# Side products in the score tiles' three PSUM banks, and a fourth bank for the max tiles, in a one-core attention block

## The chip, the core and the metric

The kernel runs on one core of a Trainium2 chip. The metric is the time of one execution on the device, in microseconds (us). The engines are TensorE (PE in the profile; PEld is its weight load), VectorE (DVE), ScalarE (ACT), GpSimd (POOL) and SyncE, whose queue SPq issues every DMA. Each engine works through its own list of instructions in order and waits on semaphores. TensorE writes its results to PSUM, which has eight banks of 128 partitions x 512 fp32 numbers here; only DVE and ACT read it in this kernel.

## The reference

The input is x of 8 batches x 512 tokens x 128 channels, all fp32, with 16 heads of 8 channels:

```
xn  = layernorm(x)
y   = x + attention(xn) + ffn(xn)
attention: xa = layernorm(xn) * ln_g + ln_b
           q, k, v = xa @ w_qkv + b_qkv                (16 heads, hd = 8)
           s = q k^T / sqrt(8) + rel_bias[i - j]       (512 x 512 per head)
           softmax(s) v, heads joined, @ w_out + b_out
ffn:       xr, xk = mixes of xn and xn shifted by one token (mu_r, mu_k)
           sigmoid(xr W_r^T) * (relu(xk W_k^T)^2 W_v^T)
```

## The kernel before

**Tiles.** For each batch there are 16 heads x 4 blocks of 128 rows. A head's scores are made twice. A *max tile* (`max_tile_of`, line 499) is 128 queries x 512 keys; DVE reduces it to the negated row maximum (`reduce_tile`, line 736, which increments `rows_maxed`). A *score tile* (`score_tile_of`, line 513) is 128 keys x 512 queries with the maximum already subtracted through two extra rows of the operands; ACT takes its exponential (`exp_tile`, line 583, which increments `probs_ready`). Four score tiles are the 4 heads of a group for one block of keys; `av` (line 525) multiplies them with V into `av_ps`. The profile shows each `av` as 8 matmuls.

**Steps.** A batch is 16 steps (`STEPS`). In each step i runs from 0 to 3, and TensorE issues, in this order written out by hand: a max tile six steps ahead (`LEAD`), score tile (s, i), then the `av` of the step before if i equals `AV_AFTER` (2 in batches 0 and 7, 1 in the six between), then a *side product* if the table `PLAN` has one at this place. ACT and DVE follow the same order of s and i, each with its own part. The kinds are "first" (batch 0), "middle" (a hardware loop over batches 1 to 6) and "last" (batch 7).

**Side products.** There are 18 for each batch: transposes of the normalised input (`xaT`, `xnT`), the projections `q`, `k`, `v`, `r`, `kf`, `kv`, `out`, the transposes of the attention output (`o0` to `o3`, `onT`) and of the row maxima (`m0` to `m3`). An `m` product waits until DVE has reduced all 16 maxima of its group. ACT then copies it (line 649) and DVE, after one more reduction, subtracts (line 753, which increments `m_low`); two DMAs bring the two rows to the score operand. An `o` product is read by DVE (lines 760 and 765), `out` by DVE, the others by ACT after the exponential of the same place. "prev", "this" and "next" in `PLAN` say which batch a product belongs to; batch 0 has no "prev" ones and batch 7 no "next" ones.

**Banks.** `max_ps` has three banks, `sc_ps` three, `av_ps` one and `sh_ps` one. Max tile and score tile n use bank n mod 3 (the last tile of a batch uses bank 1). Each waits until the tile that had its bank has been read. All side products share `sh_ps`: `take_bank` waits until the reader of the side product before has finished.

Of the kernel before, what the change touches and what calls it, by code (L numbers as in the profile page):

```python
# [7 lines left out]
B, T, C, H, HD = 8, 512, 128, 16, 8  # L8
P = 128
TB = T // P  # L10
# [51 lines left out]
def bank(tile):  # L62


    return 1 if tile == 4 * STEPS - 1 else tile % 3


def since_bank(tile):

    back = 1  # L70
    while bank((tile - back) % (4 * STEPS)) != bank(tile):
        back += 1
    return back
# [8 lines left out]
def build(nc, x, weights, cols, rows, rel_in, k_rel, ident, out, scratch, rel_scratch):  # L82
# [4 lines left out]
    with ctx:  # L87
# [315 lines left out]
        def _(pe):  # L403
            last_use = []

            def take_bank(name, b):

                if last_use:
                    before, of = last_use
                    count = of + 1  # L410
                    if before[0] == "m":
# [10 lines left out]
                last_use[:] = name, b  # L422

            def transposes(src, made, ready=None, base=0):
                for j in range(TB):
                    if ready is not None:
                        pe.wait_ge(ready, base + j + 1)
                    last = nc.tensor.transpose(sh_ps[:, j * P:(j + 1) * P], src[:, j * P:(j + 1) * P], idf[:, :])  # L428
                last.then_inc(made, 1)

            def by_token(lhs, w, made):
                for j in range(TB):
                    last = nc.tensor.matmul(sh_ps[:, j * P:(j + 1) * P], lhs[:, j * P:(j + 1) * P],  # L433
                                            w_sb[:, w, :], start=True, stop=True)
                last.then_inc(made, 1)

            def by_channel(w, rhs, made):
                nc.tensor.matmul(sh_ps[:, :], w_sb[:, w, :], rhs[:, :], start=True, stop=True).then_inc(made, 1)  # L438
# [3 lines left out]
            def use(name, b):  # L442

                take_bank(name, b)
                if name == "xnT":
                    transposes(xn_tok[:, :, :].rearrange(flat), xnT_made, xn_ready, 4 * b)
                elif name == "xaT":
                    transposes(xa_tok[:, :, :].rearrange(flat), xaT_made, xa_ready, 4 * b)
                elif name == "q":
                    pe.wait_ge(xaT_ready, b + 1)  # L450
                    by_channel(W_Q, xaT, q_made)
                elif name == "k":
                    by_channel(W_K, xaT, k_made)
                elif name == "v":
                    by_token(xaT, W_V, v_made)
                elif name == "r":
                    pe.wait_ge(xr_ready, b + 1)
                    by_token(xrT, W_R, r_made)
                elif name == "kf":
                    pe.wait_ge(xk_ready, b + 1)  # L460
                    by_channel(W_KF, xkT, kf_made)
                elif name == "kv":
                    pe.wait_ge(kact_ready, b + 1)
                    by_token(kact, W_VF, kv_made)
                elif name[0] == "m":
# [12 lines left out]

            def max_tile_of(tile, b):
# [15 lines left out]
                free = n - since_bank(tile) + 1  # L495
# [6 lines left out]
            def score_tile_of(s, b, i):  # L502

                g, kt = s // 4, s % 4
                n = b * 4 * STEPS + 4 * s + i
# [521 lines left out]
```

## Time and profile before

| | |
|---|---|
| time, three runs | 494.6 us median (491.32 to 495.07) |
| profiled execution | 494.74 us, span 493.0 us |
| PE / DVE / ACT / POOL busy | 438.0 / 364.6 / 334.3 / 169.6 us |
| PE idle-before of the max tiles' weight loads, put down to DVE | 122.7 us, 189 times |
| DVE idle, put down to max tiles | 90.5 us, 111 times |
| ACT idle, put down to score tiles | 61.5 us, 95 times |
| granted TensorE clock, mean over the span | 0.991 |

Busy time is the time in which an engine has an instruction under way. TensorE's matmuls overlap and their ends are modelled, so that its starts say more than its busy time. "Idle before" a weight load is counted on the weight-load row alone: the matmul row can be busy meanwhile. The timeline's rows merge instructions of one kind that follow each other: "x4" with 2.07 us are four exponentials, the first of which takes 0.60 us and each further one 0.49 more.

### The profile page before, as it was taken

To read this page: it belongs to the slowest core of one execution; us is meant where nothing else is said; L and a number is where in the kernel's file an instruction comes from. 1 tells how busy PE (TensorE), PEld (TensorE's weight loads), DVE (VectorE), ACT (ScalarE), POOL (GpSimd) and SP (SyncE) were. 2 spreads that over 40 slices of the span, in tenths; PEclk is the share of its full clock that TensorE was granted. 3 is DMA by queue.
4 is the path that set the end of the run, shared out by engine and by line. 5 is a ranking of instruction groups with operands and counts; after the bars stand their busy time and mean duration, and the time that the engine had idled before them with its cause. 6 is when DMAs were issued, how large, how long until landed. Compare 5 with 4: busy or idle time off the path is not lost.

```text
span 493.0 us, 9653 instructions
## 1 busy us (share of the span) xinstructions
PE 438.0 (89%) x2620; PEld 186.2 (38%) x2620; DVE 364.6 (74%) x714; ACT 334.3 (68%) x651; POOL 169.6 (34%) x284
## 2 busy tenths in 40 slices
PE   5752799999999999999999999999999999999984
PEld 3421433433443334433443444333443344333322
DVE  5943568787778877897779777887789778898701
ACT  2200267777777876788777877787678877777781
POOL 3540352354415360536235441536053623300000
PEclk9999999999999999999999999999999999999996
DMA  7444204111331114111411133011411141110000
GB/s 203 138 117 141 87 4 133 60 35 33 105 114 34 35 39 145 33 33 33 149 65 33 33 103 113 33 33 42 142 33 33 33 154 60 33 34 23 3 2 21
DMA packets 21092, 33.28 MB, mean 68 GB/s; under 512 B 2665, under 2 KB 10089, under 8 KB 21075
## 3 DMA queue, kind: packets, MB, share of 16 engines
q1 hardware_dynamic: 21075, 33.07, 21.7%
q8 instruction: 8, 0.13, 0.1%
q14 instruction: 9, 0.07, 0.0%
HBM read 15.83 MB, written 15.47 MB: 63 GB/s over the span
## 4 chain that ended last, share of the span: by engine, by line
PE 68%; DVE 12%; DMA 6%; SPq 5%; issue 4%; ACT 2%; POOL 1%; DVEq 0%; ACTq 0%; POOLq 0%
PE av_ps L525 23%; PE max_ps L499 22%; DVE negmax L736 11%; PE sh_ps L433 7%; PE sh_ps L428 5%; PE sh_ps L438 5%; PE sc_ps L513 4%; DMA scratch<-parts_k 3%; SPq L352 2%; SPq L276 1%; PE sh_ps L468 1%; ACT probs L583 1%; DMA rel_scratch<-rel_parts 1%; SPq L335 1%; DMA K<-scratch 1%
## 5 line engine op out<-in xcount | busy, mean ns | idle before, releaser
L736 DVE TENSOR_REDUCE negmax<-max_ps 128x1 f32<-128x512 f32 x512 | 324.7, 683 | 92.0 <-PE max_ps L499 90.5
L583 ACT ACTIVATE probs<-sc_ps 128x512 f32<-128x512 f32 x512 | 273.4, 603 | 63.3 <-PE sc_ps L513 61.5
L499 PE MATMUL max_ps<-K,Q 48*128 48x512 f32 x512 | 198.3, 469 | 28.2 <-DMA K<-scratch 11.2
L513 PE MATMUL sc_ps<-Q,K 50*128 50x512 f32 x512 | 193.9, 456 | 2.6 <-ACT probs L583 1.8
L499 PEld LDWEIGHTS max_ps<-K,Q 48*128 48x128 f32 x512 | 87.0, 190 | 158.5 <-DVE negmax L736 122.7
L525 PE MATMUL av_ps<-probs,V 128*32 128x512 f32 x1024 | 137.2, 608 | 2.9 <-ACT probs L583 2.9
L513 PEld LDWEIGHTS sc_ps<-Q,K 50*128 50x128 f32 x512 | 84.0, 185 | 13.9 <-ACT probs L583 8.9
L865 POOL TENSOR_TENSOR V<-v_stage,row_sb 128x32 f32<-128x32 f32 x128 | 28.2, 252 | 155.6 <-ACT v_stage L632 78.2
L649 ACT CAST nm_rows<-sh_ps 16x128 fp32r<-16x128 f32 x32 | 8.1, 252 | 39.2 <-PE sh_ps L468 39.2
L525 PEld LDWEIGHTS av_ps<-probs,V 128*32 128x32 f32 x1024 | 20.2, 108 | 36.6 <-ACT probs L583 30.7
L592 ACT COPY o_raw<-av_ps 128x512 f32<-128x512 f32 x32 | 18.8, 588 | 6.3 <-PE av_ps L525 5.5
L760 DVE RECIPROCAL rsum<-sh_ps 128x16 f32<-128x16 f32 x32 | 8.0, 251 | 20.1 <-PE sh_ps L428 20.1
L428 PE MATMUL sh_ps<-idf,o_raw 128*128 128x128 f32 x128 | 20.8, 285 | 2.0 <-ACT o_raw L592 1.2
L438 PE MATMUL sh_ps<-xaT,w_sb 128*128 128x512 f32 x30 | 18.5, 700 | 3.9 <-DVE nm_rows L753 2.9
L428 PEld LDWEIGHTS sh_ps<-idf,o_raw 128*128 128x128 f32 x128 | 13.4, 141 | 17.1 <-issue 11.4
L824 POOL TENSOR_SCALAR res<-res_next 128x512 f32<-128x512 f32 x8 | 5.0, 620 | 41.1 <-issue 41.1
L911 POOL TENSOR_TENSOR ffn<-kv_sb,gate 128x512 f32<-128x512 f32 x8 | 10.2, 1274 | 20.0 <-ACT kv_sb L637 20.0
L880 POOL TENSOR_SCALAR mix_a<-xnT,c_sb 128x512 f32<-128x512 f32 x16 | 11.1, 693 | 14.0 <-ACT xnT L600 12.3
L843 POOL TENSOR_TENSOR xa_tok<-x_less_mean,lny 128x512 f32<-128x512 f32 x7 | 7.3, 1040 | 24.4 <-DVEq L793 22.7
L468 PEld LDWEIGHTS sh_ps<-idf,negmax 128*16 128x16 f32 x32 | 2.8, 87 | 25.5 <-DVE negmax L736 20.1
L627 ACT ACTIVATE relu<-sh_ps 128x512 f32<-128x512 f32 x8 | 4.8, 599 | 9.7 <-PE sh_ps L438 9.7
L468 PE MATMUL sh_ps<-idf,negmax 128*16 128x128 f32 x32 | 8.9, 279 | 2.5 <-DVE negmax L736 2.0
(74 smaller groups left out, 327.2 us busy)
## 6 DMA issues: line engine op xcount, KB each, us to landing
scratch<-parts_q SPq DMA_DIRECT2D x24, 256.0 KB
scratch<-parts_k SPq DMA_DIRECT2D x24, 256.0 KB
Q<-scratch SPq DMA_DIRECT2D x62, 96.0 KB
K<-scratch SPq DMA_DIRECT2D x62, 96.0 KB
out<-y_sb SPq DMA_DIRECT2D x8, 256.0 KB, 4.6
Q<-nm_rows SPq DMA_DIRECT2D x64, 8.0 KB
x_all<-x SPq DMA_DIRECT2D x1, 768.0 KB, 7.9
rel_scratch<-rel_parts SPq DMA_DIRECT2D x3, 256.0 KB
```

What stands on the lines that cost most here:

```text
L428: last = nc.tensor.transpose(sh_ps[:, j * P:(j + 1) * P], src[:, j * P:(j + 1) * P], idf[:, :])
L433: last = nc.tensor.matmul(sh_ps[:, j * P:(j + 1) * P], lhs[:, j * P:(j + 1) * P], w_sb[:, w, :], start=True, stop=True)
L438: nc.tensor.matmul(sh_ps[:, :], w_sb[:, w, :], rhs[:, :], start=True, stop=True).then_inc(made, 1)
L468: nc.tensor.transpose(sh_m, negmax[:, g % 2, :], idf[:, :]).then_inc(m_made, 1)
L499: nc.tensor.matmul(max_ps[:, bank(tile), :], Q[part, head // 2, i * P:(i + 1) * P], K[part, head // 2, :], start=True, stop=True).then_inc ...
L513: nc.tensor.matmul(sc_ps[:, bank(4 * s + i), :], K[part, head // 2, kt * P:(kt + 1) * P], Q[part, head // 2, :], start=True, stop=True).th ...
L525: last = nc.tensor.matmul(av_ps[VW * hg:VW * (hg + 1), :], V[:, kt, 4 * g + hg, :], probs[:, (4 * s + i) % RING, :], start=kt == 0, stop=k ...
L583: nc.scalar.activation(probs[:, (4 * s + i) % RING, :], sc_ps[:, bank(4 * s + i), :], ACT.Exp, scale=SCALE).then_inc(probs_ready, 1)
L592: nc.scalar.copy(o_raw[:, :], av_ps[:, :]).then_inc(o_raw_ready, 1)
L736: nc.vector.tensor_reduce(negmax[:, g % 2, col:col + 1], max_ps[:, bank(tile), :], AX.X, ALU.max, negate=True).then_inc(rows_maxed, 1)
L865: last = nc.gpsimd.tensor_tensor(V[:, j, 4 * g:4 * g + 4, 0:HD], v_stage[:, j, cols_of].rearrange("p (h d) -> p h d", d=HD), row_sb[:, 0, ...
L880: nc.gpsimd.tensor_scalar(mix_a[:, :], xnT[:, 1:], c_sb[:, mu:mu + 1], 0.0, ALU.mult, ALU.add)
```

## The change

The max tiles get four banks and `sh_ps` goes. Score tiles and side products share the three banks of `sc_ps`. `ring_order` lists the 64 score tiles and 18 side products of a middle batch in TensorE's order, and item n gets bank n mod 3. 82 items leave a remainder of 1, so that the last score tile is moved to bank 1. The same table holds for batches 0 and 7, where some items are left out. Before each item TensorE waits (`take`) until the item that had its bank last has been read: for a score tile its exponential, for a side product its reader. A max tile now waits for the reduction of the tile four before it, where it was three. The order of instructions on each engine, the computation and the DMAs stay as they are.

```
+MAX_BANKS = 4
+SC_BANKS = 3
+def ring_order():
+    order = []
+    for s in range(STEPS):
+        for i in range(4):
+            order.append((s, i))
+            use = PLAN.get(s, [None] * 3)[i] if i < 3 else None
+            if use is not None:
+                order.append(use)
+    return order
+RING_ORDER = ring_order()
+REL_BANK = 1
+SC_BANK = {(u if isinstance(u[0], int) else u[0]): n % SC_BANKS for n, u in enumerate(RING_ORDER)}
+if len(RING_ORDER) % SC_BANKS == 1:
+    SC_BANK[STEPS - 1, 3] = 1
...
 def bank(tile):
-    return 1 if tile == 4 * STEPS - 1 else tile % 3
+    return tile % MAX_BANKS
...
-        max_ps = ctx.enter_context(nc.psum_tensor("max_ps", [P, 3, T], fp32))
-        sc_ps = ctx.enter_context(nc.psum_tensor("sc_ps", [P, 3, T], fp32))
+        max_ps = ctx.enter_context(nc.psum_tensor("max_ps", [P, MAX_BANKS, T], fp32))
+        sc_ps = ctx.enter_context(nc.psum_tensor("sc_ps", [P, SC_BANKS, T], fp32))
...
-        sh_ps = ctx.enter_context(nc.psum_tensor("sh_ps", [P, T], fp32))
...
-            last_use = []
-            def take_bank(name, b):
-                if last_use:
-                    before, of = last_use
+            holders = {}
+            def take(item, b):
+                at = SC_BANK[item]
+                if at in holders:
+                    before, of = holders[at]
                     count = of + 1
-                    if before[0] == "m":
+                    if isinstance(before, tuple):
+                        done, count = probs_ready, of * 4 * STEPS + 4 * before[0] + before[1] + 1
+                    elif before == "rel":
+                        done = rel_full_ready
+                    elif before[0] == "m":
                         done, count = m_low, 4 * of + int(before[1]) + 1
...
                     pe.wait_ge(done, count)
-                last_use[:] = name, b
+                holders[at] = item, b
...
-                free = n - since_bank(tile) + 1
+                free = n - MAX_BANKS + 1
                 if positive(free):
                     pe.wait_ge(rows_maxed, free)
...
-                free = n - since_bank(4 * s + i) + 1
-                if positive(free):
-                    pe.wait_ge(probs_ready, free)
+                take((s, i), b)
```

TensorE's order of work is the same in both; the waits differ. In the two places below a row is an instruction with the semaphores that it waits for, and "..." stands for the sequencer's register arithmetic.

TensorE, middle loop, steps 6 and 7, from the product `m2` (reads `negmax`) to the next `av`. Before:

```order
L468 MATMUL sh_ps<-idf,negmax 16x128 [waits rows_maxed]
L499 MATMUL max_ps<-K,Q 128x512 [waits rows_maxed]
L513 MATMUL sc_ps<-Q,K 128x512 [waits probs_ready]
...
L499 MATMUL max_ps<-K,Q 128x512 [waits rows_maxed]
L513 MATMUL sc_ps<-Q,K 128x512 [waits probs_ready]
...
L499 MATMUL max_ps<-K,Q 128x512 [waits rows_maxed]
L513 MATMUL sc_ps<-Q,K 128x512 [waits probs_ready]
...
L499 MATMUL max_ps<-K,Q 128x512 [waits rows_maxed]
L513 MATMUL sc_ps<-Q,K 128x512 [waits probs_ready]
L525 MATMUL av_ps<-probs,V 32x512 [waits probs_ready]
```

After the change:

```order
L501 REGISTER_ALU [waits probs_ready]
L502 MATMUL sc_ps<-idf,negmax 16x128 [waits rows_maxed]
...
L533 MATMUL max_ps<-K,Q 128x512 [waits rows_maxed]
L544 MATMUL sc_ps<-Q,K 128x512 [waits th_ready]
L533 MATMUL max_ps<-K,Q 128x512 [waits rows_maxed]
L544 MATMUL sc_ps<-Q,K 128x512 [waits probs_ready]
...
L533 MATMUL max_ps<-K,Q 128x512 [waits rows_maxed]
...
L544 MATMUL sc_ps<-Q,K 128x512 [waits m_low]
...
L533 MATMUL max_ps<-K,Q 128x512 [waits rows_maxed]
L544 MATMUL sc_ps<-Q,K 128x512 [waits probs_ready]
L556 MATMUL av_ps<-probs,V 32x512 [waits probs_ready]
```

The third score tile behind `m2` waited for an exponential and now waits for `m_low`, the end of DVE's read of `m2`; the first one waits for `th_ready`, ACT's read of `r`.

TensorE, middle loop, step 13, the product `o2` (reads `o_raw`). Before:

```order
L499 MATMUL max_ps<-K,Q 128x512 [waits rows_maxed]
L513 MATMUL sc_ps<-Q,K 128x512 [waits probs_ready]
...
L499 MATMUL max_ps<-K,Q 128x512 [waits rows_maxed]
L513 MATMUL sc_ps<-Q,K 128x512 [waits probs_ready]
...
L499 MATMUL max_ps<-K,Q 128x512 [waits rows_maxed]
L513 MATMUL sc_ps<-Q,K 128x512 [waits probs_ready]
...
L428 MATMUL sh_ps<-idf,o_raw 128x128 [waits o_raw_ready,m_low]
L428 MATMUL sh_ps<-idf,o_raw 128x128 x3
...
L499 MATMUL max_ps<-K,Q 128x512 [waits rows_maxed]
L513 MATMUL sc_ps<-Q,K 128x512 [waits probs_ready]
L525 MATMUL av_ps<-probs,V 32x512 [waits o_raw_ready,v_ready,probs_ready]
```

After the change:

```order
L533 MATMUL max_ps<-K,Q 128x512 [waits rows_maxed]
L544 MATMUL sc_ps<-Q,K 128x512 [waits probs_ready]
...
L533 MATMUL max_ps<-K,Q 128x512 [waits rows_maxed]
L544 MATMUL sc_ps<-Q,K 128x512 [waits probs_ready]
...
L533 MATMUL max_ps<-K,Q 128x512 [waits rows_maxed]
L544 MATMUL sc_ps<-Q,K 128x512 [waits probs_ready]
L462 MATMUL sc_ps<-idf,o_raw 128x128 [waits o_raw_ready,probs_ready]
L462 MATMUL sc_ps<-idf,o_raw 128x128 x3
...
L533 MATMUL max_ps<-K,Q 128x512 [waits rows_maxed]
L544 MATMUL sc_ps<-Q,K 128x512 [waits probs_ready]
L556 MATMUL av_ps<-probs,V 32x512 [waits o_raw_ready,v_ready,probs_ready]
```

`o2` waited for `m_low`, the reader of the side product before it (`m3`), and now waits for `probs_ready`: the exponential of the score tile three items back.

## Rows read from the trace of the kernel before

**Rows 1.** The page's costliest groups: busy and mean ns, then idle time and its releaser.

```profile
L736 DVE TENSOR_REDUCE negmax<-max_ps 128x1 f32<-128x512 f32 x512 | 324.7, 683 | 92.0 <-PE max_ps L499 90.5
...
L499 PEld LDWEIGHTS max_ps<-K,Q 48*128 48x128 f32 x512 | 87.0, 190 | 158.5 <-DVE negmax L736 122.7
```

**Rows 2.** Busy time in us of one stretch: the 16 steps of one batch.

```profile
core 0: us, PE busy (x) PEld busy (x) DVE busy (x) ACT busy (x) POOL busy (x), PEclk, DMA share, GB/s
216.35:269.91 53.56, 51.34 (x328) 21.71 (x326) 43.22 (x78) 41.42 (x82) 21.54 (x35) 1.00 0.20 65
```

**Rows 3.** Timeline, 262.6 to 267.3 us: start, us, engine, line, op, tile, count, idle and releaser.

```profile
262.60 0.49 PE L513 MATMUL sc_ps<-Q,K 50*128 50x512 f32 x1
...
263.16 2.07 ACT L583 ACTIVATE probs<-sc_ps 128x512 f32<-128x512 f32 x4 [0.63 <-PE sc_ps L513]
...
263.87 0.50 PE L499 MATMUL max_ps<-K,Q 48*128 48x512 f32 x1 [0.16 <-DVE negmax L736]
...
264.31 1.06 PE L525 MATMUL av_ps<-probs,V 128*32 128x512 f32 x8
...
265.31 0.49 PE L513 MATMUL sc_ps<-Q,K 50*128 50x512 f32 x1
...
265.92 2.07 ACT L583 ACTIVATE probs<-sc_ps 128x512 f32<-128x512 f32 x4
266.19 0.66 PE L428 MATMUL sh_ps<-idf,o_raw 128*128 128x128 f32 x4
...
267.21 1.06 PE L525 MATMUL av_ps<-probs,V 128*32 128x512 f32 x8
```

**Rows 4.** Timeline, step 4's first tiles and the product `onT`, columns as in Rows 3.

```profile
235.47 1.08 ACT L583 ACTIVATE probs<-sc_ps 128x512 f32<-128x512 f32 x2 [0.70 <-PE sc_ps L513]
...
235.80 0.44 PE L428 MATMUL sh_ps<-idf,o_n 128*128 128x128 f32 x2
```

**Rows 5.** Timeline, the product `kv` of step 10.

```profile
256.44 1.71 ACT L583 ACTIVATE probs<-sc_ps 128x512 f32<-128x512 f32 x3 [0.73 <-PE sc_ps L513]
...
257.17 1.05 PE L433 MATMUL sh_ps<-w_sb,kact 128*128 128x128 f32 x7
```

**Rows 6.** Timeline, the border between two batches: step 0 and its product `xaT`.

```profile
220.82 1.57 ACT L583 ACTIVATE probs<-sc_ps 128x512 f32<-128x512 f32 x3 [0.63 <-PE sc_ps L513]
...
221.42 0.66 PE L428 MATMUL sh_ps<-idf,xa_tok 128*128 128x128 f32 x4
```

**Rows 7.** Timeline, the product `m2` and what reads it.

```profile
245.24 0.28 PE L468 MATMUL sh_ps<-idf,negmax 128*16 128x128 f32 x1
...
245.45 0.49 PE L513 MATMUL sc_ps<-Q,K 50*128 50x512 f32 x1
245.63 0.26 ACT L649 CAST nm_rows<-sh_ps 16x128 fp32r<-16x128 f32 x1 [0.63 <-PE sh_ps L468]
...
245.97 0.69 DVE L736 TENSOR_REDUCE negmax<-max_ps 128x1 f32<-128x512 f32 x1 [0.94 <-PE max_ps L499]
...
246.02 0.39 PE L499 MATMUL max_ps<-K,Q 48*128 48x512 f32 x1
246.58 0.27 DVE L753 TENSOR_TENSOR nm_rows<-sh_ps,nm_rows 16x128 fp32r<-16x128 f32 x1
246.72 0.50 PE L499 MATMUL max_ps<-K,Q 48*128 48x512 f32 x1 [0.32 <-DVE negmax L736]
...
247.16 1.06 PE L525 MATMUL av_ps<-probs,V 128*32 128x512 f32 x8
```

**Rows 8.** Timeline, the product `k` behind `m1`.

```profile
231.54 0.40 PE L499 MATMUL max_ps<-K,Q 48*128 48x512 f32 x1
232.11 0.27 DVE L753 TENSOR_TENSOR nm_rows<-sh_ps,nm_rows 16x128 fp32r<-16x128 f32 x1
...
232.43 1.12 PE L438 MATMUL sh_ps<-xaT,w_sb 128*128 128x512 f32 x2 [0.50 <-DVE nm_rows L753]
```

**Rows 9.** Timeline, products that wait for their bank: `m3` of batch 0, `o0` of batch 7.

```profile
98.17 0.28 PE L468 MATMUL sh_ps<-idf,negmax 128*16 128x128 f32 x1 [0.24 <-ACT kv_sb L637]
...
451.19 0.66 PE L428 MATMUL sh_ps<-idf,o_raw 128*128 128x128 f32 x4 [0.35 <-DVE y_sb L745]
```

More of the change, by code:

```diff
@@ L59, in plan, with holders_after @@
     return None if use is None or use[1] == {"first": "prev", "middle": None, "last": "next"}[kind] else use
-def bank(tile):
-    return 1 if tile == 4 * STEPS - 1 else tile % 3
[L68 to L73, printed above, removed]
+MAX_BANKS = 4
[14 more added lines that the diff above has]
+    SC_BANK[STEPS - 1, 3] = 1
+BACK = {"prev": -1, "this": 0, "next": 1}
+def holders_after(b):
+    last = {}
+    for u in RING_ORDER:
+        if isinstance(u[0], int):
+            last[SC_BANK[u]] = u, b
+        else:
+            last[SC_BANK[u[0]]] = u[0], b + BACK[u[1]]
+    return last
+def bank(tile):
+    return tile % MAX_BANKS
 def rows_of(head, count):
@@ L421, in take_bank, with transposes @@
                     pe.wait_ge(done, count)
-                last_use[:] = name, b
-            def transposes(src, made, ready=None, base=0):
+                holders[at] = item, b
+            def transposes(name, src, made, ready=None, base=0):
                 for j in range(TB):
@@ L434, in by_token, with by_channel @@
                                             w_sb[:, w, :], start=True, stop=True)
                 last.then_inc(made, 1)
-            def by_channel(w, rhs, made):
-                nc.tensor.matmul(sh_ps[:, :], w_sb[:, w, :], rhs[:, :], start=True, stop=True).then_inc(made, 1)
+            def by_channel(name, w, rhs, made):
+                nc.tensor.matmul(sh(name), w_sb[:, w, :], rhs[:, :], start=True, stop=True).then_inc(made, 1)
             flat = "p j c -> p (j c)"
             def use(name, b):
-                take_bank(name, b)
+                take(name, b)
@@ L532, in _ @@
             pe.wait_ge(rel_loaded, 16)
-            nc.tensor.matmul(sc_ps[:, 1, :], rel_sb[:, 0:P], rel_sb[:, P:], start=True, stop=True).then_inc(rel_made, 1)
+            nc.tensor.matmul(sc_ps[:, REL_BANK, :], rel_sb[:, 0:P], rel_sb[:, P:], start=True, stop=True).then_inc(rel_made, 1)
+            holders[REL_BANK] = "rel", 0
             use("xaT", 0)
@@ L536, in _ @@
             use("q", 0)
-            nc.tensor.matmul(sc_ps[:, 0, :], w_sb[:, W_K, :], xaT[:, :], start=True, stop=True).then_inc(k_made, 1)
+            use("k", 0)
             for name in ("xnT", "v", "r", "kf"):
@@ L550, in body @@
                 of = {"prev": b - 1, "this": b, "next": b + 1}
-                last_use[:] = ("kv" if kind == "first" else "m0"), b
+                if kind != "first":
+                    holders.update(holders_after(b - 1))
                 for s in range(STEPS):
@@ L582, in exp_tile @@
                 act.wait_ge(score_tile, n + 1)
-                nc.scalar.activation(probs[:, (4 * s + i) % RING, :], sc_ps[:, bank(4 * s + i), :], ACT.Exp,
+                nc.scalar.activation(probs[:, (4 * s + i) % RING, :], sc_ps[:, SC_BANK[s, i], :], ACT.Exp,
                                      scale=SCALE).then_inc(probs_ready, 1)
@@ L604, in read_out @@
                         act.wait_ge(v_made, b)
-                    ins, done = nc.scalar.activation(xaT[:, :], sh_ps[:, :], ACT.Identity, bias=c_sb[:, C_B:C_B + 1],
+                    ins, done = nc.scalar.activation(xaT[:, :], sh(name), ACT.Identity, bias=c_sb[:, C_B:C_B + 1],
                                                      scale=c_sb[:, C_G:C_G + 1]), xaT_ready
@@ L612, in read_out @@
                         act.wait_ge(parts_ready[n], b)
-                        ins, done = nc.scalar.activation(full[n][:, :], product_of(n, b), ACT.Identity, bias=bias), full_ready[n]
+                        ins, done = nc.scalar.activation(full[n][:, :], sh(name), ACT.Identity, bias=bias), full_ready[n]
                     else:
-                        ins, done = nc.scalar.activation(parts[n][:, 0, :], product_of(n, b), ACT.Identity,
+                        ins, done = nc.scalar.activation(parts[n][:, 0, :], sh(name), ACT.Identity,
                                                          bias=bias), high_ready[n]
@@ L626, in read_out @@
                         act.wait_ge(kact_ready, b)
-                    ins, done = nc.scalar.activation(relu[:, :], sh_ps[:, :], ACT.Relu), relu_ready
+                    ins, done = nc.scalar.activation(relu[:, :], sh(name), ACT.Relu), relu_ready
                 elif name == "v":
@@ L648, in read_out @@
                         act.wait_ge(m_loaded[(g + 2) % 4], 32 * (before + 1))
-                    ins, done = nc.scalar.copy(nm_rows[:, g % 2, 0, :], sh_m), m_high
+                    ins, done = nc.scalar.copy(nm_rows[:, g % 2, 0, :], sh_m(name)), m_high
                 else:
```

68 lines of the change are left out of this document (35 added, 33 removed).

## The prediction

> **What bounds the kernel now.** I read the page first, then one batch in the timeline. The page's groups seem to say that TensorE waits for DVE: the weight loads of the max tiles stood idle for 122.7 us behind reductions, and DVE was idle for 90.5 us behind max tiles [rows 1]. That would make a fourth max bank worth much. But a weight load's idle time runs on while matmuls are under way. In the 16 steps of one batch, 53.56 us long, PE is busy for 51.34, DVE for 43.22 and ACT for 41.42 [rows 2]. So the order of TensorE's starts has to be read, and what ended the last wait before each.
>
> Call the four tile pairs of a step of the middle loop A and B (i = 2 and 3, right behind an `av`), C and D (i = 0 and 1 of the next step, ahead of the next `av`). Take the step without a side product [rows 3]. Score A starts at 262.60. Its exponential starts at 263.16. Four exponentials take 2.07 us there and two take 1.08 [rows 4], so the first ends 0.60 after its start and each further one 0.49 later; B's ends at 263.16 + 1.09 = 264.25. The `av` waits for just that one and starts at 264.31, 0.06 later; the next A follows at 265.31. The max tile of D did wait for DVE, until 263.87 [rows 3], but `av` could not have started before 264.31 in any case. The `m2` step shows the same: D's max tile waits until 246.72, A's score starts at 245.45, and `av` starts 1.71 us behind it at 247.16, as in the plain step (264.31 - 262.60 = 1.71) [rows 3, 7]. The wait for DVE lies under the wait for ACT.
>
> Steps with a side product at i = 0 are full on TensorE: A at 265.31, `o2` at 266.19, `av` at 267.21, though B's exponential had ended at 265.92 + 1.09 = 267.01 [rows 3]. There each delay on TensorE is paid at once.
>
> **The change, part by part.**
>
> *The fourth max bank.* It removes waits that are covered. The cover is the exponential of B. I put the gain at 0. One exception is `kv`, behind a step in which a wait for DVE pushed B's tile: it starts at 257.17 and could now start once A's exponential is read, 256.44 + 0.60 + 0.06 = 257.10 [rows 5], so 0.07 us. DVE's other work doesn't shrink.
>
> *A side product at i = 0 behind `av`.* TensorE's order is A, B, C, product, D. With three banks the product takes A's bank and must wait for A's exponential; before, only for the reader of a product several us back. Two forms:
> - `onT`, `r`, `o3`: A's exponential starts at 235.47, ends 0.60 later, plus 0.06 is 236.13, against the start at 235.80: **+0.33** [rows 4]. Three of them: 0.99 us.
> - `o2`, `o1`, `out`: ACT first copies `av_ps`, A's exponential starts at 265.92, so 266.58 against 266.19: **+0.39** [rows 3]. Three of them: 1.17 us.
> - `kv` and `v` follow steps that are already late: 0.
> Nothing covers this: `av` stays 1.02 us behind the start of `o2` (267.21 - 266.19), which gives 267.60, later than B's exponential at 267.01 plus 0.06 [rows 3]. What queues behind a waiting product is D's max and score tile and the `av`; behind that, every engine.
>
> *The border of two batches.* The last score tile of a batch is moved to bank 1, where `xaT` is too. So `xaT` waits for B's exponential, not A's: 220.82 + 1.09 + 0.06 = 221.97 against 221.42 [rows 6]: **+0.55**.
>
> *The `m` products.* Behind `m2` TensorE issues A, B, C, D. Score C takes `m2`'s bank and now waits for `m_low`. That is a long way round: A's max tile, its reduction from 245.97, the subtraction 246.58 to 246.85 [rows 7]. `k` shows what such a wait costs in release: subtraction over at 232.11 + 0.27 = 232.38, start at 232.43, 0.05 [rows 8]. So score C starts at 246.90, where the pair C started at 246.02 before. A to C is two pairs in 0.57 us, so D is 0.29 behind C, and `av` is 0.44 behind D (247.16 - 246.72): 247.63 against 247.16 [rows 7], **+0.47**. It holds for `m0`, `m2` and `m3`: 1.41 us. Behind `m1` the product `k` already waits for `m_low`; score C, which was ready at 231.54, now waits for it too and `k` comes one pair later [rows 8]: +0.29. The `m` product's own wait for its group's maxima is unchanged, and its DMAs leave at the same distance from it.
>
> *Other waits.* Score tiles three items behind the remaining products find them read, because a second of `av` or of product work lies between; this I put at 0, with 0.2 each for six of them as the upper end (1.2 us).
>
> *Sum for a middle batch:* 0.99 + 1.17 + 0.55 + 1.41 + 0.29 - 0.07 = **4.34 us**. Bounds: below, only the waits behind `m` and at the border (1.41 + 0.29 + 0.55 = 2.25); above, 4.34 + 1.2 = 5.5. Since every term is read from starts a few hundred ns apart, I take 4.34. Six batches: 26.0 us.
>
> *Batches 0 and 7.* Their `av` stands behind A (i = 2). Its microsecond lies between an `m` or an i = 0 product and the tile that would wait, so these costs vanish. But items left out of the table leave eight score tiles whose bank was used two tiles back. Each may be an exponential's spacing later, 0.49 at most [rows 3, 4]; I take 0.4, so 3.2. Against that, products no longer wait for each other: 0.35 at `o0`, 0.24 at `m3` and about as much at `m2` of batch 0 [rows 9], together 0.8. Net +2.4; bounds -0.8 and +4. The opening stretch, up to the first max tile, waits for DMAs behind the q and k parts; the order of its products changes little and I put it at 0.
>
> *Total:* 494.74 (the profiled execution, 0.1 above the median of 494.6) + 26.0 + 2.4 = **523 us**.
>
> **The rivals.**
>
> *A, faster: the fourth bank and the rotation pay.* Mechanism: the idle time of the weight loads [rows 1] counts in full where D's max tile waits, six times in a batch at 0.3 [rows 7], plus the 0.50 of `k` behind `m1` [rows 8], while the products' new waits are covered. Gain 6 x 0.3 + 0.5 = 2.3 a batch, 14 in all: **481**. It decides if `av` starts before B's exponential allows; both steps that I read start 0.06 behind it. The Trainium skill speaks for this rival: "Perfetto Trace Analysis", section Matmuls, says that independent groups of matmuls should rotate through the PSUM banks so that ACT or DVE empties one while the next is computed. Side products do rotate after the change and did not before; but their old bank was awaited for long in one place of a middle batch, the 0.50 of `k` [rows 8]. Chance 3%.
>
> *B, no change.* The new waits fall into time that is idle anyway, and of each of the six waits of i = 0 products 0.1 us is left: 0.6 a batch, 3.6 in all, **498**. Against it: steps with i = 0 products have no idle time. Chance 5%.
>
> *C, half.* The i = 0 products cost nothing because the reads shift ahead as TensorE falls behind; only `m`, `k` and the border remain, 2.25 a batch: 494.7 + 13.5 = **508** (510 with the end batches). Chance 12%.
>
> *D, it spreads.* While score C waits for `m_low`, D's max tile waits behind it in TensorE's list, DVE runs dry (it already stood idle 0.94 there [rows 7]), and the next reads by DVE and ACT come late to the next bank's taker. Upper bound of 5.5 a batch and 1.5 more for six further late reads of 0.25: 7 x 6 + 4 = 46, **541**. Chance 10%.
>
> **The numbers.** The forecast has 70%; its own range is 515 to 532. The range 508 to 541 leaves out A and B and the tails. A change of 1% is about what can be told from none. Faster by over 1%: 3%. Within 1%: 5%. Slower by over 1%: 92%.
>
> **What would show it.** In the new trace, for each middle batch of about 57.9 us: i = 0 products starting 0.06 behind A's exponential's end; `av` about 2.4 us behind its `m` product's start where it was 1.92 (247.16 - 245.24) [rows 7]; `xaT` behind B's exponential; idle time of side products put down to `probs`, and of score tiles put down to `nm_rows`; less idle time of max tiles put down to DVE, with nothing gained. The forecast is wrong if `av` in the plain step comes closer than 1.71 us behind A, or if the steps of `o2` and `onT` keep their length.

## The result and the profile after

The changed kernel takes 525.84 us (median of 4 runs, 525.39 to 526.86), the one before 493.8 in the same comparison; the ratio is 1.0658, 95% interval 1.0611 to 1.0706. The profiled execution has a span of 525.1 us, 32.1 more than before.

First the page's groups of the changed kernel (line, engine, operation, tiles, count, then busy us, mean ns, and idle us before it with its releaser), the ones that answer to [rows 1] and the weight loads of the score tiles:

```profile
L769 DVE TENSOR_REDUCE negmax<-max_ps 128x1 f32<-128x512 f32 x512 | 326.2, 682 | 118.1 <-PE max_ps L533 117.8
...
L533 PEld LDWEIGHTS max_ps<-K,Q 48*128 48x128 f32 x512 | 86.8, 191 | 127.2 <-DVE negmax L769 75.6
L544 PEld LDWEIGHTS sc_ps<-Q,K 50*128 50x128 f32 x512 | 83.2, 186 | 55.7 <-ACT probs L616 22.7
```

The reductions now follow each other no more closely than before, they stand idle longer: 117.8 us behind max tiles, where it was 90.5. The idle time of the max tiles' weight loads that is put down to DVE has fallen from 122.7 to 75.6 us, 47 less, and the kernel is 32 us slower: that idle time was not what set the end. The idle time of the score tiles' weight loads has grown instead, from 13.9 to 55.7 us; the page of the kernel before has it as:

```profile
L513 PEld LDWEIGHTS sc_ps<-Q,K 50*128 50x128 f32 x512 | 84.0, 185 | 13.9 <-ACT probs L583 8.9
```

One batch of 16 steps by stretch, in the columns of [rows 2]:

```profile
core 0: us, PE busy (x) PEld busy (x) DVE busy (x) ACT busy (x) POOL busy (x), PEclk, DMA share, GB/s
229.42:287.49 58.07, 53.95 (x328) 23.16 (x327) 43.57 (x78) 42.28 (x82) 21.56 (x35) 1.00 0.19 60
```

The instructions are the same 328 of PE, 78 of DVE and 82 of ACT as in [rows 2]; the batch is 58.07 us, where that one was 53.56. PE's busy time has grown by 2.6 us without an instruction more. Busy time is not work alone: two score tiles that start right behind each other are one row of 0.73 us (in the rows of e8_after_av2 below), while one that starts apart takes 0.49 us by itself. The start of `xaT` in each batch gives the batch's length more exactly. Timeline, TensorE, columns start, us, engine, line, operation, tiles, count, idle before and its releaser:

```profile
174.12 0.66 PE L462 MATMUL sc_ps<-idf,xa_tok 128*128 128x128 f32 x4 [0.52 <-ACT probs L616]
...
232.20 0.66 PE L462 MATMUL sc_ps<-idf,xa_tok 128*128 128x128 f32 x4 [0.51 <-ACT probs L616]
```

Three middle batches, from 174.12 to the start at 348.32, take 58.07 us each; before, from 168.17 to 328.23, they took 53.35. Six of these differences of 4.72 are 28 us; 1.4 us more lie ahead of the first middle batch's `xaT` (116.04 against 114.68) and 2.5 in what follows the last.

The plain step and the step of `o2`, the places of [rows 3], timeline of the changed kernel:

```profile
276.48 0.49 PE L544 MATMUL sc_ps<-Q,K 50*128 50x512 f32 x1
...
277.04 2.07 ACT L616 ACTIVATE probs<-sc_ps 128x512 f32<-128x512 f32 x4 [0.60 <-PE sc_ps L544]
...
278.17 0.16 PEld L556 LDWEIGHTS av_ps<-probs,V 128*32 128x32 f32 x8 [0.31 <-ACT probs L616]
...
279.17 0.50 PE L544 MATMUL sc_ps<-Q,K 50*128 50x512 f32 x1
...
279.79 1.58 ACT L616 ACTIVATE probs<-sc_ps 128x512 f32<-128x512 f32 x3
280.44 0.42 PEld L462 LDWEIGHTS sc_ps<-idf,o_raw 128*128 128x128 f32 x4 [0.74 <-ACT probs L616]
...
281.46 0.16 PEld L556 LDWEIGHTS av_ps<-probs,V 128*32 128x32 f32 x8 [0.24 <-ACT probs L616]
```

Score A to `av` is 278.17 - 276.48 = 1.69 us with four max banks, 1.71 with three; between these two starts no row waits for DVE any more, and the distance is the same. `o2` starts 280.44 - (279.79 + 0.60) = 0.05 behind the end of A's exponential, the row names ACT's `probs` as what it waited for, and `av` follows it by 1.02 as before. From score A to `o2` it is 1.27 us, where it was 0.88.

`m2`, the place of [rows 7]:

```profile
257.91 0.09 PEld L502 LDWEIGHTS sc_ps<-idf,negmax 128*16 128x16 f32 x1 [0.84 <-DVE negmax L769]
...
258.12 0.50 PE L544 MATMUL sc_ps<-Q,K 50*128 50x512 f32 x1
...
258.65 0.69 DVE L769 TENSOR_REDUCE negmax<-max_ps 128x1 f32<-128x512 f32 x1 [0.94 <-PE max_ps L533]
...
258.70 0.40 PE L533 MATMUL max_ps<-K,Q 48*128 48x512 f32 x1
259.26 0.27 DVE L786 TENSOR_TENSOR nm_rows<-sc_ps,nm_rows 16x128 fp32r<-16x128 f32 x1
...
259.59 0.49 PE L544 MATMUL sc_ps<-Q,K 50*128 50x512 f32 x1 [0.49 <-DVE nm_rows L786]
...
260.24 0.16 PEld L556 LDWEIGHTS av_ps<-probs,V 128*32 128x32 f32 x8 [0.36 <-issue]
```

The third max tile starts at 258.70, and its score tile C at 259.59, behind the subtraction's end at 259.26 + 0.27 = 259.53. `m2` to `av` is 2.33 us, where it was 1.92.

### The profile page after: what moved, and what is told of

Same layout as the page of the kernel before. It is cut to its first block, busy times and chain, and to the rows that moved or that the text cites. A ratio compares the mean times of both kernels' runs of the same rounds, so it can differ in the third digit from the quotient of the medians.

```text
span 525.1 us, 9654 instructions
## 1 busy us (share of the span) xinstructions
PE 459.5 (88%) x2620; PEld 199.5 (38%) x2620; DVE 367.0 (70%) x714; ACT 340.7 (65%) x651; POOL 169.6 (32%) x284
## 4 chain that ended last, share of the span: by engine, by line
PE 75%; ACT 6%; SPq 6%; issue 6%; DMA 3%; DVE 2%; DVEq 1%; ACTq 0%
PE av_ps L556 25%; PE max_ps L533 20%; PE sc_ps L544 10%; PE sc_ps L462 7%; PE sc_ps L467 7%; ACT probs L616 6%; PE sc_ps L472 4%; SPq L381 2%; PE sc_ps L502 1%; SPq L305 1%; DMA scratch<-parts_k 1%; DVE nm_rows L786 1%; DMA rel_scratch<-rel_parts 1%; SPq L357 1%; SPq L364 1%
## 5 line engine op out<-in xcount | busy, mean ns | idle before, releaser
L769 DVE TENSOR_REDUCE negmax<-max_ps 128x1 f32<-128x512 f32 x512 | 326.2, 682 | 118.1 <-PE max_ps L533 117.8
L616 ACT ACTIVATE probs<-sc_ps 128x512 f32<-128x512 f32 x512 | 277.8, 601 | 79.7 <-PE sc_ps L544 77.3
L544 PE MATMUL sc_ps<-Q,K 50*128 50x512 f32 x512 | 199.9, 459 | 16.8 <-DVE nm_rows L786 11.9
L533 PE MATMUL max_ps<-K,Q 48*128 48x512 f32 x512 | 188.4, 459 | 17.4 <-DMA K<-scratch 12.6
L533 PEld LDWEIGHTS max_ps<-K,Q 48*128 48x128 f32 x512 | 86.8, 191 | 127.2 <-DVE negmax L769 75.6
L544 PEld LDWEIGHTS sc_ps<-Q,K 50*128 50x128 f32 x512 | 83.2, 186 | 55.7 <-ACT probs L616 22.7
L682 ACT CAST nm_rows<-sc_ps 16x128 fp32r<-16x128 f32 x32 | 8.0, 251 | 38.3 <-PE sc_ps L502 38.3
L462 PE MATMUL sc_ps<-idf,o_raw 128*128 128x128 f32 x128 | 21.3, 290 | 6.3 <-ACT probs L616 4.2
L793 DVE RECIPROCAL rsum<-sc_ps 128x16 f32<-128x16 f32 x32 | 8.0, 250 | 22.0 <-PE sc_ps L462 22.0
L462 PEld LDWEIGHTS sc_ps<-idf,o_raw 128*128 128x128 f32 x128 | 13.7, 143 | 21.8 <-ACT probs L616 14.7
L472 PE MATMUL sc_ps<-xaT,w_sb 128*128 128x512 f32 x32 | 20.5, 731 | 1.0 <-ACT xaT L638 1.0
L467 PE MATMUL sc_ps<-w_sb,oT 128*128 128x128 f32 x64 | 10.2, 307 | 2.6 <-ACT probs L616 1.9
L467 PE MATMUL sc_ps<-w_sb,kact 128*128 128x128 f32 x64 | 10.2, 307 | 1.5 <-ACT probs L616 1.5
```

What stands on the lines that cost most here:

```text
L462: last = nc.tensor.transpose(sh(name)[:, j * P:(j + 1) * P], src[:, j * P:(j + 1) * P], idf[:, :])
L467: last = nc.tensor.matmul(sh(name)[:, j * P:(j + 1) * P], lhs[:, j * P:(j + 1) * P], w_sb[:, w, :], start=True, stop=True)
L472: nc.tensor.matmul(sh(name), w_sb[:, w, :], rhs[:, :], start=True, stop=True).then_inc(made, 1)
L533: nc.tensor.matmul(max_ps[:, bank(tile), :], Q[part, head // 2, i * P:(i + 1) * P], K[part, head // 2, :], start=True, stop=True).then_inc ...
L544: nc.tensor.matmul(sc_ps[:, SC_BANK[s, i], :], K[part, head // 2, kt * P:(kt + 1) * P], Q[part, head // 2, :], start=True, stop=True).then ...
L616: nc.scalar.activation(probs[:, (4 * s + i) % RING, :], sc_ps[:, SC_BANK[s, i], :], ACT.Exp, scale=SCALE).then_inc(probs_ready, 1)
```

## The experiments

Each kernel is one edit of the changed kernel, or of the one before where the name says so. The table gives each one's median, its ratio to the kernel before from the same comparison, with the 95% interval, and the mean length of a middle batch, from the starts of `xaT` in its own trace.

| kernel | banks: max / score tiles and shared / own | us, median | ratio | middle batch, us |
|---|---|---|---|---|
| before | 3 / 3 scores only / 1 | 493.8 | 1 | 53.35 |
| changed | 4 / 3 / - | 525.84 | 1.0658 (1.0611 to 1.0706) | 58.07 |
| e1_max3 | 3 / 3 / - | 529.25 | 1.0677 (1.0627 to 1.0728) | 58.08 |
| e2_xaT_own | 3 / 3 / `xaT` | 524.56 | 1.0593 (1.0554 to 1.0631) | 57.23 |
| e3_m_own | 3 / 3 / `m0` to `m3` | 511.41 | 1.0332 (1.0298 to 1.0366) | 55.67 |
| e4_i0_own | 3 / 3 / ten at i = 0 | 510.03 | 1.0333 (1.0283 to 1.0383) | 55.65 |
| e5_shared4 | 3 / 4, table / - | 505.71 | 1.0258 (1.0219 to 1.0297) | 53.05 |
| e6_half_reduce_before | as before | 486.76 | 0.9856 (0.9801 to 0.9911) | 52.5 |
| e7_half_reduce_after | as changed | 520.84 | 1.0576 (1.0511 to 1.0641) | 57.0 |
| e8_after_av2 | as changed | 508.91 | 1.0331 (1.0280 to 1.0383) | 55.12 |
| e9_shared4_all | 3 / 4, table / - | 492.71 | 0.9968 (0.9939 to 0.9996) | 53.27 |
| e10_shared4_all_av2 | 3 / 4, table / - | 496.84 | 1.0047 (1.0015 to 1.0079) | 53.78 |

**Is the fourth max bank worth anything?** The first edit takes it away from the changed kernel; the bank then lies unused.

```
-MAX_BANKS = 4
+MAX_BANKS = 3
-    return tile % MAX_BANKS
+    return 1 if tile == 4 * STEPS - 1 else tile % 3
```

> The changed kernel with three max banks in place of four, so one PSUM bank is unused; the sharing of the score tiles' three banks stays. Theory (the fourth max bank saves only waits that lie under the wait for B's exponential or for a product's reader): within 2 us of the changed kernel's 525.8, so 525 to 528, of which 0.1 us a batch is kv. Rival (the fourth bank gives back some of the cost, as max tiles wait less for DVE): six waits of 0.3 us in each of six middle batches, 11 us more, 537.

A middle batch is 58.08 us with three max banks and 58.07 with four, and the ratios, 1.0677 and 1.0658, lie in each other's intervals. The fourth bank is worth nothing that could be measured here. The median of 529.25 lies 1 us above what was expected. In its trace the surplus stands behind the last middle batch, where it took 63.2 us to the end and the changed kernel 60.6; the granted clock was 0.61 from 510 to 515 us and 0.50 from there on, while the changed kernel kept 1.00 until 515 us.

The other side of that question is asked of the kernel before, where DVE's reductions are made shorter. Both of the following kernels leave out half of the keys in the maximum.

```
-max_ps[:, bank(tile), :], AX.X, ALU.max,
+max_ps[:, bank(tile), 0:T // 2], AX.X, ALU.max,
```

> The kernel before, with each of DVE's 512 reductions over 256 of the 512 columns (the maxima are those of half the keys). Each should take about 0.35 us for 0.63, which frees 0.28 x 64 = 18 us of DVE in 53.6 us. Theory (the waits of max tiles for DVE lie under the wait for the exponential): only kv's 0.3, 0.3 of k's wait for m_low and the opening's last max tiles shorten: 486 to 490. Rival (DVE's waits bound the plain and the m steps): the six waits of about 0.3 us a batch go as well and the steps close up by 0.3 to 0.46 each, 2.3 us a batch or more, 478 or less.

Page of that kernel, the group of the reductions:

```profile
L736 DVE TENSOR_REDUCE negmax<-max_ps 128x1 f32<-128x256 f32 x512 | 193.4, 418 | 203.4 <-PE max_ps L499 202.8
```

DVE is busy for 131 us less with them (193.4 against 324.7), and the kernel is only about 7 us faster, 1.4%; a middle batch loses 0.9 us. If the six waits of a batch counted in full, it would have been 2.3 or more. Most of DVE's freed time went into its own idle time, 202.8 us for 90.5. From one `av` to the next, in the mean of the six middle batches, step 10 (`kv`) is 0.40 us shorter, step 3 (`k` behind `m1`) 0.26 and step 8 0.10; the plain steps and those of `m0`, `m2` and `m3` keep their length within 0.01. So the waits for DVE that rival A counts in them were covered.

> The changed kernel with the same halved reductions. Theory: m_low comes 0.28 us earlier behind each m product, and score tile C with it, four times a batch: 6 x 4 x 0.28 = 6.7 us, and 2 us at the opening: 516 to 518. The waits of i = 0 products for A's exponential stay. Rival (DVE is not in the chain at all): 523 or more.

In the changed kernel a middle batch loses 58.07 - 57.0 = 1.0 us, about the 4 x 0.28 = 1.1 that were expected of an earlier `m_low`: it is in steps 3, 7, 11 and 15, the four behind `m` products, 0.26 to 0.28 each, and no other step moved by more than 0.01. DVE does stand in the changed kernel's chain, but only there. The time, 520.84, lies between the two expectations. The traces show why: the `xaT` of the first middle batch starts 2.4 us earlier (113.60 for 116.04) and six batches give 6.3, which are the expected 8 to 10; but from the last middle batch's end to the end of the span it is 62.7 us for 60.6, with a granted clock of 0.50 from 503 us on, which the changed kernel has only from about 516 us.

**Which waits cost how much?** Three kernels give some of the products a bank of their own again, as `sh_ps` was, with three max banks, and let all the other items share three. In all three no tile is moved at the border any more.

```
+SHARED = [u for u in RING_ORDER if isinstance(u[0], int) or u[0] not in OWN]
+SC_BANK = {(u if isinstance(u[0], int) else u[0]): n % 3 for n, u in enumerate(SHARED)}
+SC_BANK.update({name: 3 for name in OWN})
```

> As e1_max3, but the product xaT has the eighth bank for itself and the other 81 items share three banks in TensorE's order, which needs no moved tile at the border of two batches. Theory: the 0.62 us by which step 0 grew goes, in six middle batches and part of batch 0: 3.7 to 4.3 us less than e1_max3, so 522. Rival (the delay at the border only moves a wait that ACT or DVE sets later): within 1 us of e1_max3.

> As e1_max3, but the four m products have the eighth bank for themselves and the other 78 items share three banks, again with no moved tile at the border. Theory: besides the 0.62 of the border, steps 3, 7, 11 and 15 lose the wait of score tile C for m_low, which made them 0.45, 0.40, 0.43 and 0.42 us longer, 1.70 a batch: 10.2 us less than e2_xaT_own over the middle batches, so 512. Rival (DVE dries out behind the i = 0 products and m comes late anyway): less than half of that, 517 or more.

> As e1_max3, but the ten products at i = 0 (xaT, o3, k, onT, out, r, v, o1, kv, o2) have the eighth bank for themselves, as in the kernel before; the eight others and the score tiles share three banks in TensorE's order (72 items, no moved tile). Theory: the waits for A's exponential go (steps 1, 4, 5, 6, 9, 13: 0.43 + 0.31 + 0.38 + 0.34 + 0.43 + 0.39 = 2.28 us) and the border's 0.62; the m products' 1.70 stays. 2.9 us in six batches, 17.4: 508 to 509. Together with e3 this should add up to the kernel before within 3 us. Rival (both kinds of wait cover each other): one of e3 and e4 gives nearly all, the other nearly nothing.

Per middle batch, counted from e1_max3: `xaT` with a bank of its own gives back 58.08 - 57.23 = 0.85 us, the `m` products 58.08 - 55.67 = 2.41, the ten products at i = 0, `xaT` among them, 58.08 - 55.65 = 2.43, where 2.9 were expected. By the ratios it is 0.8% for the first and about 3.4% for each of the others.

Where the time is shows step by step. A step is the distance from one `av` to the next; the table gives how much longer it is than in the kernel before, in the mean of the six middle batches, beside the forecast. Steps that are not listed (2, 12 and 14) differ by 0.01 or less.

| step: product | forecast | changed | e2_xaT_own | e3_m_own | e4_i0_own |
|---|---|---|---|---|---|
| 0: `xaT` | 0.55 | 0.65 | -0.23 | 0.12 | -0.23 |
| 1: `o3` | 0.33 | 0.44 | 0.48 | 0.44 | 0.34 |
| 3: `k`, behind `m1` | 0.29 | 0.44 | 0.43 | -0.25 | 0.43 |
| 4: `onT` | 0.33 | 0.32 | 0.32 | 0.32 | 0.00 |
| 5: `out` | 0.39 | 0.38 | 0.37 | 0.38 | 0.00 |
| 6: `r` | 0.33 | 0.34 | 0.34 | 0.34 | 0.34 |
| 7: behind `m2` | 0.47 | 0.41 | 0.41 | 0.00 | 0.41 |
| 8: `v` | 0 | 0.24 | 0.25 | 0.24 | 0.24 |
| 9: `o1` | 0.39 | 0.43 | 0.43 | 0.43 | -0.01 |
| 10: `kv` | -0.07 | -0.09 | -0.08 | -0.08 | 0.00 |
| 11: behind `m3` | 0.47 | 0.42 | 0.41 | 0.00 | 0.41 |
| 13: `o2` | 0.39 | 0.37 | 0.38 | 0.38 | 0.00 |
| 15: behind `m0` | 0.47 | 0.41 | 0.42 | 0.00 | 0.42 |
| sum | 4.34 | 4.76 | 3.93 | 2.32 | 2.35 |

The waits behind the `m` products and those of `onT`, `out`, `o1` and `o2` go where their own group gets its bank, and only there; neither group covers the other. The surplus of e2_xaT_own, 0.85 for 0.62, is that step 0 becomes shorter than it was before the change. In e3_m_own `xaT` shares a bank again and keeps 0.12.

Steps 1, 6 and 8 hardly move in e4_i0_own, although `o3`, `r` and `v` have the bank of their own there. Step 6 shows why. Changed kernel:

```profile
254.16 0.50 PE L544 MATMUL sc_ps<-Q,K 50*128 50x512 f32 x1
...
254.62 0.29 DVE L798 TENSOR_TENSOR o_n<-sc_ps,rsum 128x128 f32<-128x128 f32 x1
254.72 1.58 ACT L616 ACTIVATE probs<-sc_ps 128x512 f32<-128x512 f32 x3 [1.41 <-PE sc_ps L544]
...
254.97 0.18 PEld L544 LDWEIGHTS sc_ps<-Q,K 50*128 50x128 f32 x1 [0.28 <-DVE o_n L798]
...
255.40 1.16 PE L467 MATMUL sc_ps<-w_sb,xrT 128*128 128x128 f32 x8
```

and e4_i0_own, with `r` in a bank of its own:

```profile
246.37 0.50 PE L552 MATMUL sc_ps<-Q,K 50*128 50x512 f32 x1
...
247.19 0.50 PE L552 MATMUL sc_ps<-Q,K 50*128 50x512 f32 x1
247.62 1.16 PE L475 MATMUL sc_ps<-w_sb,xrT 128*128 128x128 f32 x8
```

Score C takes the bank of `o0`, and DVE has read `o0` at 254.62 + 0.29 = 254.91; C starts at 254.97. `r` starts 0.08 behind the end of A's exponential (254.72 + 0.60 = 255.32), 1.24 behind score A. Without its own wait it starts 1.25 behind A (247.62 - 246.37), because C is as late as before. Two waits end at nearly the same time there, and the step pays once. The same pair stands in step 1 (score C behind the reader of `xnT`, then `o3`) and in step 8 (score C behind the reader of `kf`, then `v`). In e9_shared4_all below neither score C nor the product takes such a bank, and these three steps are within 0.04 us of the kernel before again.

**Is it the place of `av`?** In batches 0 and 7 the microsecond of `av` lies between a product and the tile that takes over its bank, which is why the forecast put these waits at nothing there. One constant makes the middle batches like them:

```
-AV_AFTER = {"first": 2, "middle": 1, "last": 2}
+AV_AFTER = {"first": 2, "middle": 2, "last": 2}
```

> The changed kernel with the av of the middle batches behind the third score tile of a step, as in batches 0 and 7, not behind the second. The microsecond of av then lies between an i = 0 product and the score tile A whose bank it takes, and between an m product and the score tile that waits for m_low. Theory: the 2.28 of the i = 0 products and the 0.62 of the border go for the most part; but now av itself stands behind score tile A, which waits for C's exponential, 1.71 us behind B: plain steps 2.66, steps with a product at i = 0 about 3.15 where they are 3.29, m steps about as long. 1 to 3 us a batch less, 508 to 520. Rival: A's wait for the third exponential takes all of it, 524 or more.

The changed kernel comes down to 508.91 us, 2.95 us a batch less. Its timeline shows where `o3` now stands:

```profile
228.35 0.73 PE L544 MATMUL sc_ps<-Q,K 50*128 50x512 f32 x2
228.69 0.39 PE L533 MATMUL max_ps<-K,Q 48*128 48x512 f32 x1
229.21 0.66 PE L462 MATMUL sc_ps<-idf,o_raw 128*128 128x128 f32 x4
229.80 0.49 PE L544 MATMUL sc_ps<-Q,K 50*128 50x512 f32 x1
230.13 0.40 PE L533 MATMUL max_ps<-K,Q 48*128 48x512 f32 x1
230.20 0.49 PE L544 MATMUL sc_ps<-Q,K 50*128 50x512 f32 x1
230.62 1.07 PE L556 MATMUL av_ps<-probs,V 128*32 128x512 f32 x8
```

`o3`, the product at 229.21, starts 0.86 us behind the first tile after `av` and has no wait for `probs`. The tiles behind it follow at once.

**Does the sharing cost, or the choice of the bank?** Give the bank that the max tiles do not need to the shared ones, and replace the fixed rotation by a table of 82 digits, in which each item takes a bank whose last holder had been read by then in the trace of before.

```
-SC_BANKS = 3
+SC_BANKS = 4
-SC_BANK = {(u if isinstance(u[0], int) else u[0]): n % SC_BANKS for n, u in enumerate(RING_ORDER)}
+SC_BANK = {(u if isinstance(u[0], int) else u[0]): int(TABLE[n]) for n, u in enumerate(RING_ORDER)}
```

> Three max banks and four banks for score tiles and all side products, with a table of 82 digits for the banks: each item takes one whose last holder was, by the starts and ends of the trace of before, read before the item is due. Theory (the cost lies in who holds the bank an item takes, not in the sharing itself): no wait of the changed kernel is left, and two of the kernel before go too, the 0.50 us of k behind m1 and in the end batches 0.24 to 0.35 us where a product waited for the one before it; 3 to 4 us less than before, so 490 (ratio 0.993). Rival (sharing the score tiles' banks costs in itself): slower than before by at least 5 us, 499.

The expected 490 was missed by 15 us. The time said 505.71, what the rival had; the trace said otherwise of the middle batches, 53.05 us, 0.3 shorter than before. From the end of the last of them (328.03 + 2 x 53.05) to the end of the span it took 68.9 us, where before has 58.1. Stretches of that end; the column behind POOL's is the granted clock:

```profile
core 0: us, PE busy (x) PEld busy (x) DVE busy (x) ACT busy (x) POOL busy (x), PEclk, DMA share, GB/s
455.00:465.00 10.00, 9.13 (x62) 3.19 (x62) 8.57 (x17) 7.52 (x16) 0.00 (x0) 1.00 0.01 2
468.00:472.00 4.00, 3.74 (x17) 1.14 (x20) 0.19 (x1) 2.37 (x5) 0.00 (x0) 0.62 0.04 10
472.00:478.00 6.00, 5.25 (x20) 0.98 (x12) 0.00 (x0) 2.48 (x5) 0.00 (x0) 0.50 0.00 0
478.00:484.00 6.00, 5.24 (x23) 1.88 (x19) 0.55 (x2) 3.64 (x7) 0.00 (x0) 0.61 0.00 0
```

and the same part of the kernel before:

```profile
465.00:472.00 7.00, 5.68 (x34) 1.81 (x35) 1.09 (x3) 5.40 (x12) 0.00 (x0) 1.00 0.02 6
472.00:478.00 6.00, 5.19 (x36) 1.73 (x36) 0.55 (x2) 5.26 (x11) 0.00 (x0) 1.00 0.00 0
478.00:484.00 6.00, 4.09 (x29) 0.98 (x22) 0.00 (x0) 3.62 (x7) 0.00 (x0) 1.00 0.00 0
```

At 472 us the granted clock of e5 is 0.50, the lower of the two levels (1.2 GHz), where before has 1.00; a row of eight `av` matmuls takes 1.94 us there instead of 1.06. In the three microseconds before it fell (465 to 468) PE was busy for 2.03, in before for 2.59: score tiles waited 0.49 and 0.48 us for exponentials two places back, because the table had been chosen for the middle batches, while batch 7 leaves items out and has its `av` one tile later. One more table tests that, chosen so that no item in batches 0 and 7 takes the bank of one less than three items back. The middle batches have no expected wait in either.

```
-TABLE of e5_shared4
+TABLE = "0320312031023123013201230132013021302301320132012031021302310310321320132102310321"
```

> As e5_shared4, three max banks and four shared banks, but with another table of 82 digits, chosen so that in batches 0 and 7 too, where items are left out, no item takes the bank of one that stands less than three items back. Theory (e5 lost its time in batch 7 alone: 68.9 us from the last middle batch's end to the end where before has 58.1, with the granted clock at 0.5 to 0.8 in stretches where before has 1.0; its middle batches, 53.05 us, were 0.3 shorter than before's 53.35): batch 7 takes 58 us again, the middle batches stay at 53.0, so 2 to 3 us less than before, 490 to 492, ratio 0.994 to 0.996. Rival (sharing itself costs batch 7 its time, whatever the table): 500 or more.

```profile
465.00:472.00 7.00, 5.70 (x36) 1.52 (x34) 0.94 (x2) 5.66 (x12) 0.00 (x0) 1.00 0.02 6
472.00:478.00 6.00, 5.01 (x36) 1.82 (x32) 0.55 (x2) 5.30 (x12) 0.00 (x0) 1.00 0.00 0
478.00:484.00 6.00, 3.58 (x23) 1.00 (x23) 0.55 (x2) 3.21 (x6) 0.00 (x0) 1.00 0.00 0
484.00:490.00 6.00, 1.76 (x12) 1.39 (x12) 0.69 (x1) 0.59 (x1) 0.00 (x0) 0.82 0.15 44
```

The expected 490 to 492 was missed by 0.7 us, the middle batches being 53.27 and not 53.0. The clock stays at 1.00 until 484 us, the end takes 490.0 - (328.18 + 2 x 53.27) = 55.3 us, and the kernel runs in 492.71 us, with a ratio of 0.9968 whose interval just leaves out 1. So side products and score tiles can share banks at no cost. That the tables differ in nothing but digits shows that e5's loss came from its table. The lower clock is not one execution's: its mean over the span is 0.919 to 0.971 in the six runs of e5 and 0.942 to 1.000 in the twelve of e9. That the extra waits are what brought it down fits the rows of one trace each and is not shown.

> As e9_shared4_all, with av in the middle batches behind the third score tile. Theory: with no wait for a side product's bank left, the place of av no longer matters for these; plain steps are bound by the reduction two max tiles back (2.71 us as in batch 7 of before, against 2.70), steps with an m product by the same (3.0 against 2.91): 0 to 1 us a batch longer than e9, 491 to 498. Rival (the gain of e8 came from av's place alone, not from hiding the sharing): 3 us a batch less than e9, 473.

With that table the later `av` costs 0.5 us a batch instead of giving back 2.95. The gain of e8_after_av2 was the hiding of the waits, as the forecast's reason for batches 0 and 7 has it.

## Why the prediction was right, and where its terms were off

The forecast was 523 us and a middle batch of about 57.9; measured are 525.84 and 58.07. Point by point:

- *The wait for DVE is covered.* It holds: e1_max3 and e6_half_reduce_before say it from both sides, and the plain step kept its length.
- *Products at i = 0 wait for A's exponential, +0.33 and +0.39.* Steps 4, 5, 9 and 13 grew by 0.32, 0.38, 0.43 and 0.37, and e4_i0_own gives all of it back: mechanism and size are shown. For `r` the +0.33 met the 0.34 of step 6 in part by luck, as score C's wait for the reader of `o0` alone costs that much, a wait that the forecast had put at 0 under "other waits". Step 1 was under-sized, +0.44 for 0.33: there score C waits for the reader of `xnT`, and ACT comes to A's exponential late because it copies `xnT` first.
- *`v`, 0.* This term was wrong. The forecast reads the batch of [rows 2], where step 8 is late for another reason: its score C waits for a DMA. Step 8 is 4.78 us there, 4.47 to 4.51 in four of the six middle batches, and 4.81 or 4.82 in all six after the change. Score C of that batch, then scores A and C of an undisturbed one:

```profile
250.00 0.18 PEld L513 LDWEIGHTS sc_ps<-Q,K 50*128 50x128 f32 x1 [0.26 <-DMA Q<-nm_rows]
...
302.73 0.50 PE L513 MATMUL sc_ps<-Q,K 50*128 50x512 f32 x1
...
303.30 0.39 PE L513 MATMUL sc_ps<-Q,K 50*128 50x512 f32 x1
```

  and of the changed kernel, with ACT's read of `kf` between them:

```profile
262.30 0.50 PE L544 MATMUL sc_ps<-Q,K 50*128 50x512 f32 x1
262.40 0.60 ACT L660 ACTIVATE relu<-sc_ps 128x512 f32<-128x512 f32 x1 [1.20 <-PE sc_ps L472]
...
263.14 0.47 PE L544 MATMUL sc_ps<-Q,K 50*128 50x512 f32 x1
```

  Score C starts 0.84 behind A, where it was 0.57, and 0.14 behind the end of that read.
- *The border, +0.55.* Step 0 grew by 0.65 (0.62 in the batch shown); `xaT` waits for B's exponential:

```profile
230.98 1.57 ACT L616 ACTIVATE probs<-sc_ps 128x512 f32<-128x512 f32 x3 [0.60 <-PE sc_ps L544]
...
232.20 0.66 PE L462 MATMUL sc_ps<-idf,xa_tok 128*128 128x128 f32 x4 [0.51 <-ACT probs L616]
```

  B's exponential ends at 230.98 + 1.09 = 232.07, and the product starts 0.13 behind it, where 0.06 had been used.
- *The `m` products, +0.47 three times, +0.29 behind `m1`.* Measured: 0.41, 0.42 and 0.41, and 0.44 for step 3. The three were over-sized by about 0.05: `av` stands 260.24 - 259.59 = 0.65 behind score C, where 0.29 + 0.44 had been added up. `k` came 0.43 behind score C (244.07 - 243.64), where a pair's spacing of 0.29 had been used.
- *`kv`, -0.07.* Step 10 is 0.09 shorter.
- *Sum.* 4.34 for a middle batch, 4.7 measured. What was short is `v` (0.24), `k` (0.15), `o3` (0.11) and the border (0.10); the three `m` terms took 0.17 of that back. *Batches 0 and 7:* 2.4 forecast, 3.9 measured, inside its bounds. The count of eight tiles was low: by `PLAN` and `SC_BANK`, batch 7 alone has eight score tiles with a bank used two items back and no `av` between, and batch 0 has five more. What each of them cost was not separated by an experiment.

Rival A (faster) fell with e1_max3 and e6_half_reduce_before, rival B (no change) with the result. Rival C (half, the i = 0 products cost nothing) fell with e4_i0_own: four of the six waits cost their full price, the other two steps grew as well. Rival D would have shown as late `m` products; DVE had its 0.94 us idle before the tile behind `m2` both times (row 258.65 above and [rows 7]). The advice that rival A drew on, the Trainium skill's "Perfetto Trace Analysis", section Matmuls, is that independent groups of matmuls should rotate through different PSUM banks, so that ACT or DVE empties one while the next group runs. In this case the rotation over three banks in TensorE's order made the kernel slower, 525.84 us for 493.8: in twelve of the sixteen steps the bank came round before its reader was done, and these steps grew by 0.24 to 0.65 us. With the table of e9_shared4_all over four banks the reading was overlapped, and a batch took 53.27 us for 53.35.

## What to carry to other kernels

Before pooling buffers, list for each taker who held the buffer last and when that one's reader ends: an in-order engine pays the difference at once, in every step that has no idle time. Look for a second wait of the same step, too: in step 6 a bank of its own for `r` gave nothing back. And read more than one batch: the one read here hid the growth of step 8. Idle time that a profile puts down to a wait is worth something only if no other wait of the same step ends later; compare the start of the instruction that all the others stand behind (here `av`) with the end of each thing it needs. A table of banks chosen by each reader's end, item by item, made the same sharing free.

## What was not expected of the hardware

The granted clock of TensorE was 0.50 to 0.62 in most of the last 35 us of e5_shared4, and the matmuls there took nearly twice as long: eight of `av` 1.94 us for 1.06. Waits of half a microsecond in batch 7 stood ahead of it; the end took 68.9 us, with the other table 55.3. In the kernel before, the same fall comes only at its very end, where the stretch from 484 to 493 us has a granted clock of 0.52. Such waits are not the only thing that the fall goes with: in the traces of e1_max3, e6_half_reduce_before and e7_half_reduce_after it came about 16 us before the end (0.50 in the last 12.5 us of e1, the last 13 of e6 and the last 15 of e7, where the changed kernel has it in the last 9), and their ends were 1.6 to 2.5 us longer than those of the kernels they were made from. What brings it on stays open.
